# A two-layer residual block with routed experts: another order in the first pair of items, and later places for the next pair's first layer

**Trace summary.** One profiled execution on the slowest core, in us unless ns is written; L12 is line 12 of the kernel. 1 busy time (PEld: TensorE's weight loads), 2 busy tenths in 40 slices (PEclk: granted clock), 3 DMA queues, 4 the chain that ended last, 5 costly groups with the idle time before them and its releaser, 6 DMA issues.

```text
span 418.3 us, 9046 instructions
## 1 busy us (share of the span) xinstructions
PE 414.3 (99%) x3625; PEld 412.3 (99%) x3625; DVE 281.5 (67%) x365; ACT 230.2 (55%) x305; POOL 3.6 (1%) x8
## 2 busy tenths in 40 slices
PE   8999999999999999999999999999999999999997
PEld 7999999999999999999999999999999999999997
DVE  6998688767677747755558856766656666655653
ACT  7766547565467436554545645555554545555441
POOL 3000000000000000000000000000000000000000
PEclk9999999999999999999999999999999999999999
DMA  7845145645554242442545322353333543242001
GB/s 241 314 174 214 39 157 190 237 141 190 202 194 158 79 152 75 152 129 100 202 152 192 109 104 101 99 189 101 137 99 144 193 152 121 106 147 81 2 0 52
DMA packets 13510, 58.79 MB, mean 141 GB/s; under 512 B 1440, under 2 KB 2208, under 8 KB 13472
## 3 DMA queue, kind: packets, MB, share of 16 engines
q1 hardware_dynamic: 13472, 58.24, 40.6%
HBM read 56.14 MB, written 2.10 MB: 139 GB/s over the span
## 4 chain that ended last, share of the span: by engine, by line
PE 97%; DMA 1%; SPq 0%; DVE 0%; ACT 0%; issue 0%
PE up_ps L629 10%; PE gate_ps L629 10%; PE up_ps L630 10%; PE gate_ps L630 10%; PE gate_ps L631 10%; PE up_ps L631 10%; PE out_ps L629 9%; PE out_ps L631 9%; PE out_ps L630 9%; PE l_ps L630 2%; PE l_ps L631 2%; PE l_ps L629 2%; DMA base<-base_wT 1%; PE up_ps L813 1%; PE gate_ps L813 1%; PE l_ps L683 1%
## 5 line engine op out<-in xcount | busy, mean ns | idle before, releaser
L463 DVE TENSOR_TENSOR w_lo<-w_raw,w_hi 128x1536 fp32r<-128x1536 f32 (+1 forms) x65 | 112.4, 1729 | 6.8 <-ACT w_hi L356 6.8
L363 ACT ACTIVATE gelu<-gate_ps 128x512 f32<-128x512 f32 x96 | 57.2, 596 | 89.0 <-PE gate_ps L631 87.9
L557 DVE SCALAR_TENSOR_TENSOR hid<-gelu,route_w,up_ps 128x512 f32<-128x512 f32 x64 | 47.8, 746 | 72.0 <-PE up_ps L631 37.3
L356 ACT ACTIVATE w_hi<-w_raw 128x1536 fp32r<-128x1536 f32 x63 | 93.4, 1482 | 3.8 <-PE out_ps L631 3.8
L383 ACT ACTIVATE hid_hi<-hid 128x512 fp32r<-128x512 f32 x96 | 60.6, 631 | 62.7 <-DVE hid L554 40.5
L463 DVE TENSOR_TENSOR hid_lo<-hid,hid_hi 128x512 fp32r<-128x512 f32 x96 | 66.0, 687 | 18.7 <-ACT hid_hi L383 18.7
L629 PE MATMUL gate_ps<-x_hi,w_lo 128*128 128x256 f32 x248 | 68.4, 276 | 0.0
L630 PE MATMUL gate_ps<-x_lo,w_hi 128*128 128x256 f32 x248 | 68.4, 276 | 0.0
L631 PE MATMUL gate_ps<-x_hi,w_hi 128*128 128x256 f32 x248 | 68.4, 276 | 0.0
L629 PE MATMUL up_ps<-x_hi,w_lo 128*128 128x256 f32 x248 | 68.4, 276 | 0.0
L630 PE MATMUL up_ps<-x_lo,w_hi 128*128 128x256 f32 x248 | 68.4, 276 | 0.0
(11 more groups left out here) (143 smaller groups left out, 850.9 us busy)
## 6 DMA issues: line engine op xcount, KB each, us to landing
w_raw<-experts SPq DMA_DIRECT2D x63, 768.0 KB, 4.4
s_raw<-shared SPq DMA_DIRECT2D x7, 384.0 KB, 3.0
outT<-y SPq DMA_DIRECT2D x7, 256.0 KB, 2.7
x_in<-x SPq DMA_DIRECT2D x3, 512.0 KB, 5.1
w_raw<-experts SPq DMA_DIRECT2D x2, 384.0 KB, 4.4
x_in<-x SPq DMA_DIRECT2D x2, 256.0 KB, 4.4
w_raw<-shared SPq DMA_DIRECT2D x1, 384.0 KB, 5.5
base<-base_wT SPq DMA_DIRECT2D x1, 256.0 KB, 4.4
```

The source lines that it names most:

```text
L356: nc.scalar.activation(w_hi[:, r % SPLIT, :], w_raw[:, r % RAW, :], ACT.Copy).then_inc(w_hi_done, 1)
L363: nc.scalar.activation(gelu[:, s % 2, :], gate_ps[s % 2][:], ACT.Gelu_apprx_tanh) \
L463: return nc.vector.tensor_tensor(out, value, hi.bitcast(F32), ALU.subtract)
L557: ins = nc.vector.scalar_tensor_tensor(hid[:, s % 2, :], gelu[:, s % 2, :], w, up_ps[s % 2][:], ALU.mult, ALU.mult)
```

**Starting point.**

| What | Before |
|---|---|
| Time, median of 3 runs | 420.25 us |
| Time of the profiled execution | 420.22 us |
| Span of the profiled execution | 418.3 us |
| TensorE busy | 414.3 us (99%) |
| VectorE busy | 281.5 us (67%) |
| ScalarE busy | 230.2 us (55%) |
| GpSimd busy | 3.6 us (1%) |
| Transfers, mean over the span | 141 GB/s |

**Computes.**

```python
x = x + (einsum('btc,oc->bto', x, W_base) + b_base
         + 2.0 * einsum('bter,eor,be->bto', einsum('btc,erc->bter', x, As), Bs, cond_8))
rw = softmax(cond_8); w, sel = top_k(rw, 2); w = w / w.sum(-1)
mlp = lambda x, g, u, d: (gelu(x @ g) * (x @ u)) @ d
x = x + sum_over_chosen(w_e * mlp(x, gate[e], up[e], down[e])) + mlp(x, shared_gate, shared_up, shared_down)
```

**Change tried.** The first pair's order becomes S0 S1 S2 R0 R1 S3 and so on, where it was S0 S1 R0 R1 S2. S2 is loaded at the start, into the third buffer of the routed weights. R0 is no longer loaded and split in two halves. The softmax goes behind the first item's x1, the choice of the first item's experts behind the second item's x1, and all other choices to step 3. The load of the GELU table goes behind the high parts of x1. GpSimd no longer waits for the routing before its first low part, and waits for the low parts of w0 before its second. Two filler matmuls fewer stand behind the first LoRA products. In all pairs but the last, the next pair's x goes from step 3 to 5, its LoRA products from 5 to 8, w0 from 5 to 10, layer 0 from 7 to 13 and x1 from 9 to 15.

```diff
-    WARM, WARM_LORA, WARM_X_LO = 15, 7, 3
-    X_STEP, LORA_STEP, W_STEP, L0_STEP, X1_STEP = 3, 5, 5, 7, 9
+    WARM, WARM_LORA, WARM_X_LO = 15, 5, 3
+    X_STEP, LORA_STEP, W_STEP, L0_STEP, X1_STEP = 5, 8, 10, 13, 15
...
-    FIRST_KINDS = [(True, 0), (True, 1)]
+    EARLY = 3
+    FIRST_KINDS = [(True, j) for j in range(EARLY)]
     for j in range(CHUNKS):
-        FIRST_KINDS += [(False, j * PER_S + i) for i in range(PER_S)] + [(True, j + 2)] * (j + 2 < CHUNKS)
+        FIRST_KINDS += [(False, j * PER_S + i) for i in range(PER_S)] + [(True, j + EARLY)] * (j + EARLY < CHUNKS)
...
-            return w_raw[:, RAW - 1, 0:CW] if j == 1 else s_raw[:]
+            return w_raw[:, RAW - j, 0:CW] if 1 <= j < EARLY else s_raw[:]
...
-                    if r == (RAW - 1 if first else RAW) and not last:
+                    if r == (RAW - 2 if first else RAW) and not last:
                         load_x(it + 1)
...
-                    elif r == RAW - 1:
-                        sp.wait_ge(s_lo_done, 2)
-                    if first and r == 0:
-                        sp.dma_start(w_raw[:, 0, 0:CW], experts[bass.ds(row, P), 0:CW]) \
-                          .then_inc(first_half_w_loaded, 16)
-                        sp.dma_start(w_raw[:, 0, CW:QW], experts[bass.ds(row, P), CW:QW]).then_inc(w_loaded[0], 16)
-                    else:
-                        sp.dma_start(w_raw[:, r % RAW, :], experts[bass.ds(row + (r % QUARTERS) * P, P), :]) \
-                          .then_inc(w_loaded[r % RAW], 16)
-                    if first and r % PER_S == PER_S - 1 and 2 + r // PER_S < CHUNKS:
-                        load_shared(2 + r // PER_S)
+                    elif r > RAW - EARLY:
+                        sp.wait_ge(s_lo_done, EARLY)
+                    sp.dma_start(w_raw[:, r % RAW, :], experts[bass.ds(row + (r % QUARTERS) * P, P), :]) \
+                      .then_inc(w_loaded[r % RAW], 16)
+                    if first and r % PER_S == PER_S - 1 and EARLY + r // PER_S < CHUNKS:
+                        load_shared(EARLY + r // PER_S)
...
-            load_shared(0)
-            load_shared(1)
+            for j in range(EARLY):
+                load_shared(j)
...
-            pool.wait_ge(routing, 5)
             for i in range(ITEMS):
                 pool.wait_ge(x_hi_done, i + 1)
+                if i == 1:
+                    pool.wait_ge(w0_lo_done, ITEMS)
...
-            nc.scalar.activation(table[:, 2:3], table[:, 3:4], ACT.Gelu_apprx_tanh)
             x_part(0, 0)
...
             first_x1_part(1)
-            first_quarter_part()
+            nc.scalar.activation(table[:, 2:3], table[:, 3:4], ACT.Gelu_apprx_tanh)
+            shared_part(2)
             pair(0, first=True)
...
-                    if first and s == 2:
-                        choose(range(3, B))
+                    if first and s == EARLY:
+                        choose(range(1, B))
                         weigh()
...
-            softmax()
-            choose([0])
             dve.wait_ge(base_loaded, 16)
             for i in range(ITEMS):
                 w0_make(0, i)
             for i in range(ITEMS):
                 w0_part(0, i)
             x1_make(0, 0)
-            choose([1, 2])
+            softmax()
             x1_part(0, 0)
             x1_make(0, 1)
+            choose([0])
             shared_part(0)
             x1_part(0, 1)
             shared_part(1)
-            first_quarter_first_half()
+            shared_part(2)
             pair(0, first=True)
```

More of the change, by code:

```diff
@@ L140, in cond_resid_kernel @@
         x_loaded = sem("x_loaded")
-        s_loaded, second_s_loaded = sem("s_loaded"), sem("second_s_loaded")
-        first_half_w_loaded = sem("first_half_w_loaded")
+        s_loaded, second_s_loaded, third_s_loaded = sem("s_loaded"), sem("second_s_loaded"), sem("third_s_loaded")
         w_loaded = [sem(f"w_loaded{i}") for i in range(RAW)]
@@ L161, in cond_resid_kernel @@
         x1_done, x1_hi_done, x1_lo_done = sem("x1_done"), sem("x1_hi_done"), sem("x1_lo_done")
-        first_half_w_hi_done, first_half_w_lo_done = sem("first_half_w_hi_done"), sem("first_half_w_lo_done")
         s_hi_done, s_lo_done = sem("s_hi_done"), sem("s_lo_done")
@@ L224, in load_shared @@
             def load_shared(j):
-                if j >= 2:
-                    sp.wait_ge(s_lo_done, 1 if j == 2 else j)
+                if j >= EARLY:
+                    sp.wait_ge(s_lo_done, 1 if j == EARLY else j)
                 sp.dma_start(s_raw_of(j), shared[j * P:(j + 1) * P, :]) \
-                  .then_inc(second_s_loaded if j == 1 else s_loaded, 16)
+                  .then_inc(second_s_loaded if j == 1 else third_s_loaded if j == 2 else s_loaded, 16)
             def store_y(it):
@@ L336, in shared_part @@
             def shared_part(j):
-                if j == 1:
-                    act.wait_ge(second_s_loaded, 16)
+                if 1 <= j < EARLY:
+                    act.wait_ge(second_s_loaded if j == 1 else third_s_loaded, 16)
                 else:
-                    act.wait_ge(s_loaded, 16 * max(j, 1))
+                    act.wait_ge(s_loaded, 16 if j == 0 else 16 * (j - EARLY + 2))
                 nc.scalar.activation(s_hi[:, j, :], s_raw_of(j), ACT.Copy).then_inc(s_hi_done, 1)
[L343 to L347, removed]
             def quarter_part(it, r, known_free=False):
@@ L364, in pair @@
                       .then_inc(gelu_done, 1)
-                    if first and s < AHEAD:
-                        if s == 0:
-                            quarter_part(it, 1, known_free=True)
+                    if first and s < EARLY - AHEAD:
+                        pass
                     elif first and s + AHEAD < STEPS:
@@ L388, in pair @@
                                 x_part(it + 1, i)
-                            if s == W_STEP:
+                            if s == W_STEP + i:
                                 w0_part(it + 1, i)
@@ L504, in shared_part @@
                 lo_part(s_lo[:, j, :], s_raw_of(j), s_hi[:, j, :]).then_inc(s_lo_done, 1)
[L506 to L512, removed]
             def quarter_part(it, r):
@@ L562, in pair @@
                             residual(it - 1, m)
-                    if first and s == 0:
-                        first_quarter_second_half()
+                    if first and s < EARLY - AHEAD:
+                        pass
                     elif first and s + AHEAD < STEPS:
@@ L796, in gate_up_by_passes @@
                                 pe.wait_ge(s_lo_done, n + 1)
[L797 to L801, removed]
                         else:
```

**Forecast.** TensorE, issuing matmuls without a pause from about 11 us, was taken to set the end; only the first stretch counted: 420.25 + 0.27 - 0.0 = 420.5 us, less a little if absorbed, 420.4 us; range 419.4 to 421.5 us.

**Outcome.** The edit hardly moved the run time (+0.25%).

| What | Before | After |
|---|---|---|
| Median of all executions | 420.2 us (21) | 421.54 us (20) |
| Ratio to the kernel before | | 1.0025, 95% interval 1.0017 to 1.0034 |
| Time of the profiled execution | 420.22 us | 421.29 us |
| Span of the profiled execution | 418.3 us | 419.4 us |

A ratio of 1.0025 makes 0.0025 x 420.2 = 1.05 us, so about 421.25 us; the two spans differ by 1.1 us.

The account below looks back on a forecast made before the run.

Parts of the forecast that it names:

- No change of 2%, a little slower: Whole kernel: 420.4 us forecast; chance 0.97 within 2%, 0.01 faster and 0.02 slower by over 2%.
- the later R0 had about 4 us more: Early steps: S2 fills one more step without routed weights, giving the later R0 about 4 us; what follows keeps its slack.
- The prediction's own way to a slower end: Step 3: R0, chosen near 13 us, takes 6.8 us to land plus two conversions; TensorE stands about 1 us, 421.5 us.
- Softmax between x1 and its low part, +0.27 us: First item, before layer 0's low part: 0.75 us of softmax starts it at about 11.20 us; TensorE waits 0.27 us more.
- Nothing back at the start: Start of layer 0: w0 waits for the transfer of base, so earlier VectorE and ScalarE bring 0.0 us.
- Later places for the next pair: no cost: Later steps: moving the next pair's LoRA and layer 0 products changes TensorE's order, not its length, unless an operand comes late.

**Why the prediction was right, and where its sum was wrong.**

**Main cause.** The changed kernel took 421.25 us for 420.2 because two parts of the change met on VectorE. The first expert's quarters were asked for only at 13.54 us, behind the second item's x1, so the high part of R0, the first of them, was ready at 20.60 us, and VectorE, idle for 2.13 us before it, had all its work of steps 1 to 3 pushed back. Then the choices of the other seven items and the routing weights, 2.5 us, stood at step 3 ahead of the low part of S3, the shared chunk of step 5. That low part ended at 29.89 us, and TensorE started step 5 at 29.99 instead of 28.82, 1.17 us late. Taking either away gave the time back: with the first four quarters from a fixed expert, and so not waiting for the choice, the ratio to the kernel before fell from 1.0025 to 0.9996 (0.9986 to 1.0006); with the choices at step 1, in VectorE's idle time, to 1.0000 (0.9990 to 1.0011). With softmax and first choice ahead of w0 again, which brings R0's request to 8.13 us, TensorE went through steps 2 to 4 with no wait, in 12.24 us for 13.41, and the ratio was 1.0004 (0.9994 to 1.0014) with a start 0.77 us later.

**No change of 2%, a little slower: right.** 420.4 us was forecast, with 419.4 to 421.5; by the ratio it is 421.25. The direction held and the size did not: +1.05 us, where +0.15 was forecast. That the direction held was luck: the one loss in the sum, at the first low part, did not come, and the loss that came stood in the sum at nothing.

**The step that failed: that the later R0 had about 4 us more.** The prediction said that S2 in the third step gives R0 about 4 us, and that what follows keeps its slack. The step is indeed 4.08 us, but the high part of R0 came 20.60 - 14.34 = 6.3 us later than before. And the slack was counted for TensorE's first use of R0 alone. There it just sufficed: step 3 lost 0.1 us. At step 5, where the low part is needed with the first product, the kernel before had only 0.47 us of slack. VectorE's queue was left out of the count: it works in order, and what is delayed with R0 includes the low parts and the choices that S3 waits behind. The prediction's own way to a slower end, a late R0 and 421.5 us, had the right cause and nearly the right price, but put the wait at step 3 and took it for the unlikely case.

**Softmax between x1 and its low part, +0.27 us: smaller, and covered.** The prediction had TensorE wait this much longer for the first item's low part. From the end of x1 to the start of its low part it took 10.73 - 10.08 = 0.65 us, where it was 0.48: +0.17 us. But layer 0 began 0.40 us earlier, and so the low part came 0.20 us earlier, not later.

**Nothing back at the start: not borne out, cause open.** The prediction held that w0 waits for the transfer of base, so that an earlier VectorE and ScalarE bring nothing. But step 2 started 0.21 us earlier. In the profile base landed 3.3 us after its issue, where it had been 4.4 us, and w0 started at 6.10 us, released by the LoRA product. The place of base in the queue is the same. In the three experiments built on the changed kernel base took 4.1 us (quarters from a fixed expert), 3.6 us (choices at step 1) and 3.2 us (softmax and first choice ahead of w0); the kernel before with only the later places had 4.2 us. So this may be the spread of a landing, or the changed start may help a little; no run took it apart. Nor did any run try the fewer filler matmuls, the later GELU table or GpSimd's waits by themselves; the sum above leaves them nothing beyond these 0.21 us.

**Later places for the next pair: no cost, as predicted.** Put alone into the kernel before, they gave a ratio of 1.0003 (0.9994 to 1.0013).

**What to carry to other kernels.**

When a transfer is moved behind other work, follow not only its first consumer but the in-order queue of the engine that prepares it: everything behind it on that queue moves too, and the wait can turn up two steps later at an operand that has nothing to do with the transfer. A block of small instructions (here 2.5 us) belongs where that engine waits for a transfer, not where it has just fallen behind. In a kernel with one engine full from end to end, moving work that is prepared in time changes nothing (a ratio of 1.0003 here), and a short look at the first microseconds is worth more than the busy shares.

**What the runs showed of the hardware that was not expected.**

**VectorE held up by GpSimd.** In the run with the softmax ahead of w0 again, GpSimd made an x_lo from 5.31 to 6.59 us; a VectorE product of 128x64 elements that began at 5.52 us took 1.15 us and ended at 6.67 us; in the changed kernel, where it began at 10.47 us as GpSimd's last x_lo ended, the same instruction took 0.22 us. The reciprocal at 5.28 us, with one input, kept its 0.20 us beside the same GpSimd instruction. The Trainium skill, page "SBUF — State Buffer", section "Who interferes with whom", states that a VectorE instruction with two SBUF inputs contends with a GpSimd instruction that reads SBUF, and that one with at most one SBUF input, outside the two-port modes, does not; the trace agrees, with 1.15 for 0.22 us and 0.20 us. The kernel before kept the two apart: its x_lo began at 6.79 us, behind the softmax. What the wait for the routing did for that is not shown, since the high part that x_lo is made from came later there (6.64 us) than the routing (6.23 us).

**Two paces of the same matmul stream.** In the changed kernel's profile TensorE issued a matmul every 0.1134 us from 12 to 20.6 us, then after the short wait for R0 (0.1 us) every 0.1178 us to 29.1 us, and after the longer wait at step 5 every 0.1134 us again; the granted clock reads 1.00 in all three stretches, the level of 2.4 GHz. Products with shared weights were as slow in the middle stretch as those with routed ones. There it cost nothing, since S3's low part set the start of step 5 in any case. In the profiled execution with the choices at step 1 the pace turned at the short wait for R0's high part (20.84 us), turned back at 21.66 us, turned again at the wait for R0's low part (22.79 us), and stayed: a late stretch of it reads

```profile
200.00:300.00 100.00, 100.00 (x851) 100.00 (x850) 63.67 (x75) 50.98 (x67) 0.00 (x0) 1.00 0.37 130
```

851 matmuls in 100 us are 0.1175 us each. What sets the pace was not tried.
